# A bias addition moved from VectorE to GpSimd, and the order of VectorE's work before the edge loop

### What does this kernel compute?

```python
xn = _layernorm(x)
x = x + gat(xn, edge_index, W, att_src, att_dst, bias) + mix(xn, W_qkv, W_out, b_out)
x = x + experts(_layernorm(x), Wg, bg, W1, b1, W2, b2)

# gat: 4 heads of 64, softmax over the edges that end in a node
h = xn @ W
logits = leaky_relu(a_src[src] + a_dst[dst])
out = relu(segment_sum(softmax_by_dst(logits) * h[src], dst) + bias)

# mix: 4 heads of 32
k = softmax(k, over the nodes)
context = einsum('bhld,bhle->bhde', k, v)
out = einsum('bhde,bhld->bhle', context, q) @ W_out + b_out
```

### What was edited?

GpSimd adds the bias `b_o` to the rows `xs` in six pieces (5, 5, 5, 5, 3 and 2 tiles), each as soon as its rows have been normalised, ahead of its wait for `h_copied`. VectorE no longer does it. VectorE makes the first five one-hots ahead of the nodes' own messages instead of after them, and waits for its own messages only before the first logits.

```diff
+RESIDUAL = ((0, 5), (5, 10), (10, 15), (15, 20), (20, 23), (23, 25))
...
                         pool.wait_ge(pool_ready, 4 + h)
+                    pool.wait_ge(kv_in, 64)
+                    for low, high in RESIDUAL:
+                        pool.wait_ge(xn_ready, high)
+                        some = xs[:, low:high, :]
+                        pool.tensor_tensor(some, some, b_o.unsqueeze(1).broadcast_to((P, high - low, D)), ALU.add).then_inc(residual_ready, 1)
                     pool.wait_ge(h_copied, NT)
...
-                                dve.wait_ge(residual_ready, NR)
+                                dve.wait_ge(residual_ready, len(RESIDUAL))
...
+                        dve.wait_ge(lanes_ready, ADS)
+                        dve.wait_ge(local_step, c * 3 + 3)
+                        for r in range(5):
+                            hot(r, r, 3)
+                        with dve.If(c == 0):
                             dve.wait_ge(self_exp, 2)
                             for i in range(NR):
                                 tiles = slice(i * UNROLL, (i + 1) * UNROLL)
                                 message = acc[:, tiles, 0:D].rearrange("p t (h c) -> p t h c", c=C)
                                 dve.tensor_tensor(message, message, self_alpha[:, tiles, :].unsqueeze(3).broadcast_to((P, UNROLL, HEADS, C)),
                                                   ALU.mult).then_inc(self_ready, 1)
-                        dve.wait_ge(lanes_ready, ADS)
-                        dve.wait_ge(self_ready, NR)
-                        dve.wait_ge(local_step, c * 3 + 3)
-                        for r in range(5):
-                            hot(r, r, 3)
-                        with dve.If(c == 0):
-                            dve.wait_ge(xn_ready, NT)
-                            dve.wait_ge(kv_in, 64)
-                            for i in range(NR):
-                                some = xs[:, i * UNROLL:(i + 1) * UNROLL, :]
-                                dve.tensor_tensor(some, some, b_o.unsqueeze(1).broadcast_to((P, UNROLL, D)), ALU.add).then_inc(residual_ready, 1)
                             dve.wait_ge(ctx_summed, 1)
...
+                        dve.wait_ge(self_ready, NR)
                         for r in range(2):
                             for part_no in range(3):
                                 logits(c * NGRP + r, r, part_no)
```

### What does the profiler show before the change?

The page is one execution under the profiler, slowest core; times in us unless marked ns, Lnnn a source line. Parts: engine busy times, 40 slices in busy tenths (PEclk is TensorE's granted clock), DMA queues, the critical chain, the costliest instruction groups (busy, mean ns, idle before and its releaser), DMA issues. The chain is left out here.

```text
span 1162.9 us, 18625 instructions
## 1 busy us (share of the span) xinstructions
PE 919.4 (79%) x5126; PEld 818.6 (70%) x5127; DVE 497.8 (43%) x1357; ACT 397.3 (34%) x1098; POOL 554.3 (48%) x572
## 2 busy tenths in 40 slices
PE   6958767766878678475776575689999999999995
PEld 5847656555766567464666464589999999999994
DVE  5756463655456547455564566811111111111111
ACT  3616332323333324232432332433333333333331
POOL 2263656665666567566656530423333333333332
PEclk8986978786678687777868767789999999999998
DMA  7332433343434334343534421946555555555551
GB/s 198 106 115 75 118 110 112 112 116 119 142 104 140 119 110 138 119 115 111 160 102 121 126 74 69 354 160 181 180 180 180 181 180 178 180 181 180 180 180 21
DMA packets 76491, 163.65 MB, mean 141 GB/s; under 512 B 11535, under 2 KB 40867, under 8 KB 76305
## 3 DMA queue, kind: packets, MB, share of 16 engines
q0 software_dynamic: 30144, 69.30, 23.2%
q1 hardware_dynamic: 45729, 93.15, 23.1%
q10 hardware_dynamic: 560, 0.52, 0.2%
HBM read 145.95 MB, written 16.99 MB: 140 GB/s over the span
## 5 line engine op out<-in xcount | busy, mean ns | idle before, releaser
L568 POOL DMA_INDIRECT gathered<-h_table,src_row x416 | 398.1, 957 | 236.3 <-issue 119.6
L887 PE MATMUL bank<-gathered,one_hot 128*128 128x260 f32 x832 | 274.7, 481 | 82.3 <-issue 44.3
L887 PEld LDWEIGHTS bank<-gathered,one_hot 128*128 128x128 f32 x832 | 192.0, 240 | 132.1 <-issue 98.3
L1682 ACT ACTIVATE hiddenT<-bank,b_slot 128x128 f32<-128x128 f32 x424 | 120.9, 368 | 243.1 <-PE bank L1717 243.1
L1717 PEld LDWEIGHTS bank<-xgT,acc 128*128 128x128 f32 x1696 | 200.0, 194 | 2.6
L831 PEld LDWEIGHTS bank<-adc,w_sb 128*128 128x128 f32 x832 | 136.9, 227 | 90.4 <-issue 80.6
L1660 POOL DMA_INDIRECT out<-y,add_index x53 | 84.4, 1593 | 243.3 <-DVE read_index L1750 121.7
L1717 PE MATMUL bank<-xgT,acc 128*128 128x128 f32 x1696 | 200.1, 277 | 0.0
L1735 PE MATMUL bank<-w_sb,hiddenT 128*128 x848 | 192.7, 380 | 0.0
L831 PE MATMUL bank<-adc,w_sb 128*128 x832 | 122.6, 264 | 79.7 <-issue 76.8
L1735 PEld LDWEIGHTS bank<-w_sb,hiddenT 128*128 128x128 f32 x848 | 157.0, 190 | 20.5
(11 more groups left out here) (237 smaller groups left out, 678.4 us busy)
## 6 DMA issues: line engine op xcount, KB each, us to landing
acc<-in_L_ffn_W SPq DMA_DIRECT2D x53, 1024.0 KB
w_sb<-key_table SPq DMA_DIRECT2D x52, 256.0 KB
w_sb<-in_L_ffn_W SPq DMA_DIRECT2D x8, 1024.0 KB, 12.4
gathered<-h_table,src_row POOLq DMA_INDIRECT x416
h_table<-acc SPq DMA_DIRECT2D x25, 130.0 KB, 1.8
out<-w_sb SPq DMA_DIRECT2D x5, 512.0 KB
xn_table<-w_sb SPq DMA_DIRECT2D x5, 512.0 KB
xs<-in_x SPq DMA_DIRECT2D x3, 640.0 KB, 10.2
```

The lines of the kernel that those rows point to most:

```text
L568: pool.indirect_dma_start(gathered[:, r, j, :], None, h_table, bass.IndirectOffsetOnAxis(ap=src_row[:, t:t + 1], axis=0)).then_inc(gather_ ...
L887: mm = pe.matmul(sum_bank[r % SUMS][:, 0:ROW], one_hot[:, r, j, :], gathered[:, r, j, :], start=(j == 0), stop=(j == G - 1))
L1682: op = act.activation(hiddenT[:, k, g * P:(g + 1) * P], bank[1 + 2 * k + half][:, f * P:(f + 1) * P], ACT.Gelu, bias=b1_slot[:, k, g:g + 1])
```

### How fast was the old version?

| | us |
|---|---|
| median of 3 runs (lowest, highest) | 1161.27 (1160.31, 1164.54) |
| the profiled execution's own time | 1164.73 |
| its span | 1162.9 |
| busy: TensorE matmul | 919.4 |
| busy: TensorE weight load | 818.6 |
| busy: VectorE | 497.8 |
| busy: ScalarE | 397.3 |
| busy: GpSimd | 554.3 |

### Did it help?

The kernel now needs 0.55% more time.

The change makes the kernel slower by about half a per cent: 1170.31 us median (1165.22 to 1173.05, 16 runs) against 1163.12 us (1159.43 to 1169.51, 16 runs), ratio 1.0055, 95% interval [1.0037, 1.0073]. By that ratio it is 6.4 us, between 4.3 and 8.5; the two medians lie 7.2 us apart. All these are fast runs.

The account below looks back on a forecast made before the run. The prediction held that the rest does not wait for VectorE in the front, so its removed additions only lengthen its idle time. Near-zero cost and 1 us gained on gathers: 1161.3 - 1 = about 1160.3 us, between 1155.5 and 1165.0.

Parts of the forecast that it names:

- VectorE's 7.09 us of additions lie in slack, and only its wait grows: Front before the edge loop: removing 7.09 us from VectorE grows its 5.65 us wait to about 12.7; end unmoved.
- The new order of one-hots and messages moves nothing: Front: reordering only changes what is done inside VectorE's slack, as TensorE uses neither before the attention sums are taken.
- GpSimd's additions take 22 us and fit into the pause: Front: 6400 elements a partition on GpSimd, 22.0 us, in a pause of 32.22 us that ends at 48.69.
- Their cost in the front is near zero, up to 2 us if the two engines slow one another down: Front: last addition done about 2 us before VectorE releases the tables; cost near zero, up to 2 us with mutual slowing.
- About 1 us comes back because gathers are not slowed: GpSimd's gathers beside VectorE's bias additions took 1.10 us, others 0.95; without them five gathers come about 1 us earlier.
- The strongest way to a slower end: GpSimd's additions late or holding VectorE up in the front: first gathers 4 us later, 1165 us; slower by over 0.5%: 0.06.

### Why was the prediction wrong?

The main cause of the measured slowdown that the runs show is a hold in the front, which the prediction priced at nearly nothing: three times GpSimd's addition of 2.45 us holds up a tiny instruction of VectorE on which the normalisation waits, and the last table copy ends 4.2 us later (52.77 against 48.54 us). With the hold taken away, by an operand in PSUM or by pieces of one tile, it ended at 48.37 and 48.87 us. A second cost goes with the length of VectorE's program ahead of the experts, 700 us later, where nothing was edited; the time from the first to the last scaling of an expert's output is 378.8 us against 375.7 to 376.5 in unchanged kernels, 2.3 to 3.1 us more.

Less some 0.6 us between the last table copy and the edge loop this gives 5.9 to 6.7 us, where 6.4 (4.3 to 8.5) were measured. That they agree so well is partly luck. The edge loop in between is left out of this sum: from its first to its last weighing it took 597.8 us with the change and 593.4 to 600.6 us in four kernels with the old length of VectorE's program, so a single trace does not fix the sum to better than some microseconds. The forecast also started from 1161.3 us, and the kernel before came out at 1163.1; with the measured ratio the changed kernel would have been outside the range from either.

Point by point:

- **VectorE's 7.09 us of additions lie in slack, and only its wait grows.** Right. The idle time ahead of the attention sums grew from 5.65 to 12.23 us, close to the forecast 12.7. The slack has no fixed size: in two kernels with the new order and VectorE's additions it was 1.30 and 8.49 us.
- **The new order of one-hots and messages moves nothing.** Right as to the order, wrong as to the edit. With VectorE's new order alone, the additions left where they were, the kernel was 0.65 and 0.68% slower than before on two chips; with one idle copy more on VectorE, which brings its instruction count back from 3168 to 3169, the ratio was 1.0006 [0.9984, 1.0028].
- **GpSimd's additions take 22 us and fit into the pause.** They fit, the last one ending 2.4 us before the last table copy, and were over-priced: 12.4 us in all on GpSimd's rows (four times 2.45 us for 1280 columns, 1.54 for 768, 1.09 for 512). The price came from GpSimd's product of 512 columns, 1.76 us from 10.12 in the trace before, which had itself been held: VectorE's own product with both inputs in SBUF ran from 10.07 to 10.76, and by estimate 0.67 us of waiting and the 1.09 us of the addition of 512 columns make the 1.76.
- **Their cost in the front is near zero, up to 2 us if the two engines slow one another down.** This is the step that failed: the term was 4.2 us. The prediction treated it as a general slowing. It is a hold: an instruction of five columns that needs two tensors from SBUF waited until the running addition ended, 1.97 us instead of 0.17, three times, on the path of ScalarE and TensorE. With one of its tensors taken from PSUM it took 0.16 us beside the same addition and the front ended at 48.37 us; beside memsets of 1.84 us it took 0.17 us. The Trainium skill, page "SBUF — State Buffer", section "Who interferes with whom", says that an instruction of VectorE with two inputs in SBUF contends with one of GpSimd that reads SBUF and not with one that only writes it. It also calls the pair of ports that the two engines share an exclusive lock. These traces agree: 1.97 us beside an addition, 0.17 us beside a memset, and an end just behind that of the addition (30.58 against 30.55). The trace before had shown it already, in rows that were not read: VectorE's product, GpSimd's product of 1.76 us that comes 0.05 us behind it, and a shift of two columns that ends with GpSimd's product (11.88):

```profile
10.07 0.69 DVE L1044 TENSOR_TENSOR w_sb<-w_sb 128x512 f32<-128x512 f32 x1 [4.79 <-DMA w_sb<-in_L_gnn_att_dst]
10.87 1.03 DVE L936 SCALAR_TENSOR_TENSOR w_sb<-moments,rstd 128x2 f32<-128x2 f32 x1
```

- **About 1 us comes back because gathers are not slowed.** The gathers there did take 0.94 to 0.95 us instead of 1.10. From the last table copy to the first weighing (VectorE's product of gathered rows and weights) it is 58.9 us with the change and 59.5 before, 0.6 us less; kernels that keep those additions on VectorE have 58.0 to 62.0, so a gain of this size is not shown.
- **The strongest way to a slower end: the table copies come 4 us later, and nothing gives it back, 1165 us.** This way came true in its mechanism, a hold in the front, and nearly in its size. It was stated, but given hardly any weight (0.06 for all that is slower by over 0.5%). That the 4 us reach the end is not shown by a run of its own: the whole change without the hold was 0.38% and 0.20% slow against 0.55% with it, and the intervals overlap. The second cost on top helped to carry the time out of the range.
- **Nothing behind the edited part changes.** This was assumed without being said. The experts' share was not in the sum, and no row of the front could have shown it.

What is shown and what is not: that one instruction more on VectorE, ahead of the experts, removes the 0.65% of the new order alone, with the pause of 0.25 us back and the experts at 376.2 us, is shown by a run. That all of the 0.65% lay among the experts is not: on one chip the new order alone was 7.9 us slower than the kernel before, and its experts took 2.4 to 2.8 us more. Where the rest lies is open. That the same cost is in the whole change rests on its trace, which has the same 6.6 instead of 9.6 us of idle time ahead of the scaling; no run added seven instructions to it. The whole change without the hold was 0.38% [0.13, 0.64] slow with one tensor of the held instruction taken from PSUM and 0.20% [-0.08, 0.49] with GpSimd's additions in pieces of one tile. That is what a second cost of 2.3 to 3.1 us would leave, but the experts took 379.6 and 383.0 us in their traces, so this agreement is loose.

Why a pause at that place in VectorE's program helps is open. With it VectorE scales an output 0.1 us later in every second tile. GpSimd starts to add that output up 1.19 us after the start of the scaling and the next gather 3.09 us after it, in every trace, so both come 0.1 us later too; and yet the gather is less often what ends last (0.9 to 2.1% of the span against 3.3 to 5.3%). A meeting with the transfers of the next expert's weights would fit and was not tried. Where the pause comes from is open too. In the new order alone, with one instruction less, the 0.1 us lies behind the scaling (0.39 instead of 0.26 us of idle time ahead of the next copy of an index), so it goes with the place of the code and not with the scaling itself. The Trainium skill, page "Runtime: NRT & Kernel Launch", section "Instruction fetch mechanics", says that instructions are fetched in blocks, in sequence, and that a taken branch to outside the fetched window must wait for its block. A loop that lies differently against such blocks could behave so, but no run here shows a block's edge.

### What carries over to other kernels?

Before work is given to GpSimd beside a running pipeline, list VectorE's instructions with two tensors in SBUF that lie on the path there, look whether one beside earlier work of GpSimd takes longer than its twins, and ask at which moment the new work is released; a tiny one waited until an addition of 2.45 us had ended. Short pieces and an operand in PSUM took the cost to the table copies away here; a release at another moment was not tried. When a small edit ahead of a long loop moves the time by half a per cent and the edited part does not show it, measure the loop itself in both traces and try one idle instruction before believing a story about the edit.

### What did the runs show that was not expected?

- One copy of one column on VectorE, worth 0.14 us of its time, took 0.65% off the kernel with the new order alone (1.0065 and 1.0068 against 1.0006), while one memset of 8 elements on GpSimd in the kernel before changed nothing (1.0010).
- GpSimd's issue of a gather took 1.09 to 1.10 us beside VectorE's additions with both inputs in SBUF, in all seven kernels that have those additions there, and 0.94 to 1.59 us for the first of them. In the same stretch of the four kernels without the additions it took 0.94 to 0.95 us. Beside VectorE's products with one input in PSUM it stayed at 0.94 to 0.95 us.
- The idle time that the kernels have in VectorE's program near the end of the experts' loop moves from ahead of one instruction to behind it when the program is one instruction shorter.
